# Attention layer 2 and score for two chunks at once in 64-column tiles, with the gated recurrence ten slots behind

### Which function is being tuned?

```python
hs = _gru(hist, gru_W, gru_U, gru_b)                      # 50 steps, 128 units
emb = concat([hs, news_b - hs, news_b, hs * news_b])
a = relu(emb @ att_W1 + att_b1)                           # 128 units
a = relu(a @ att_W2 + att_b2)                             # 64 units
ats = sigmoid(a @ att_W3 + att_b3)                        # one score per row and step
def au_step(h, xs):                                       # second recurrence
    u = sigmoid(xu_t + h @ au_Uu)
    r = sigmoid(xr_t + h @ au_Ur)
    c = tanh(xc_t + r * (h @ au_Uc))
    u_ = at_t * u
    return (1.0 - u_) * h + u_ * c
x = batchnorm(concat([h_final, news]))                    # then three dense layers
```

### What does the change do?

The second layer is computed once per step (four slots) for all four chunks, as two pairs. Each chunk of a pair has 64 output partitions of one bank. The score is one bank with four groups of 32 partitions; four of its rows are written to DRAM and read back to all partitions. The gated recurrence goes from 3 to 10 slots behind the GRU, and the state history from 4 to 12 places.

```diff
-B_SCORE, B_GR, B_GU = B_XH, B_R, B_Z
+B_SCORE, B_GR, B_GU = B_R, B_R, B_Z
+B_PAIR = (B_XH, B_A2)
-    LOOP_LO = 3 * NC
+    LAG = 10
+    HIST = 3 * NC
+    LOOP_LO = 4 * NC
-    LAST = ITEMS + 4
+    LAST = ITEMS + LAG + 1
+    TILED = 5
+    SCORED = TILED + NC
...
# sync engine
+            def spread_scores(scored, used, stored):
+                sp.wait_ge(s_ready, scored)
+                if used is not None:
+                    sp.wait_ge(gus_ready, used)
+                sp.dma_start(score_rows[:, :], s_rows[0:P:P // NC, :]).then_inc(rows_stored, 16)
+                sp.wait_ge(rows_stored, stored)
+                sp.dma_start(score[:, :, :], score_rows.partition_broadcast(P)).then_inc(score_landed, 16)
...
# GpSimd, slot
-                if has(low - 4):
-                    pool.wait_ge(score_ready, at(4))
+                if has(low - LAG - 1):
+                    pool.wait_ge(score_landed, landed(LAG + 1))
                     g.tensor_tensor(gus[:, k, :], gu[:, k, :], score[:, c, :], ALU.mult).then_inc(gus_ready, 1)
...
# ScalarE, slot
+            def relu_2(p, count):
+                act.wait_ge(a2_pe[p], count)
+                a.activation(ps[:, B_PAIR[p], :], ps[:, B_PAIR[p], :], ACT.Relu, bias=b_att2[:, 0:1]).then_inc(a2p_ready[p], NC)
+            def high_2(p, count):
+                act.wait_ge(a2p_ready[p], count)
+                a.activation(a2_hi[:, p, :], ps[:, B_PAIR[p], :], ACT.Copy).then_inc(a2hi_ready[p], NC)
...
-                if has(low - 3):
-                    a.activation(a2l[:, (low - 3) % 2, :], ps[H:P, B_A2, :], ACT.Copy).then_inc(a2l_ready, 1)
-                if has(low - 4):
-                    a.activation(score[:, (low - 4) % NC, :], ps[:, B_SCORE, :], ACT.Sigmoid,
+                if score_of(low - 1):
+                    a.activation(s_rows[:, :], ps[:, B_SCORE, :], ACT.Sigmoid,
+                if pairs_of(low - 1):
+                    relu_2(0, paired(s0 + (off - 1)))
+                    high_2(0, paired(s0 + (off - 1)))
...
-                    a.activation(a2[0:H, (low - 3) % 2, :], ps[0:H, B_A2, :], ACT.Relu).then_inc(a2hi_ready, 1)
...
# VectorE, slot
+            def low_2(p, count):
+                dve.wait_ge(a2hi_ready[p], count)
+                v.tensor_tensor(a2_lo[:, p, :], ps[:, B_PAIR[p], :], a2_hi[:, p, :], ALU.subtract).then_inc(a2lo_ready[p], NC)
...
-                    v.scalar_tensor_tensor(out=ps[0:H, B_A2, :], in0=ps[0:H, B_A2, :], scalar=b_att2[0:H, 0:1],
-                                           in1=a2l[:, (low - 3) % 2, :], op0=ALU.add, op1=ALU.add).then_inc(a2p_ready, 1)
-                    v.scalar_tensor_tensor(out=a2[H:P, k, :], in0=ps[0:H, B_A2, :], scalar=0.0,
-                                           in1=a2[0:H, k, :], op0=ALU.max, op1=ALU.subtract).then_inc(a2lo_ready, 1)
...
# TensorE
+            def scores(count):
+                for p in range(2):
+                    pe.wait_ge(a2lo_ready[p], count)
+                for part in (a2_hi, a2_lo):
+                    for p in range(2):
+                        done = m.matmul(ps[p * H:(p + 1) * H, B_SCORE, :], w3_pair[:, :], part[:, p, :],
+                                        start=part is a2_hi, stop=part is a2_lo)
+                done.then_inc(score_pe, NC)
+            def attention_2(p):
+                done = None
+                for w, a1 in ((w_hi, a1_hi), (w_lo, a1_hi), (w_hi, a1_lo)):
+                    for k in range(2):
+                        done = m.matmul(ps[k * H:(k + 1) * H, B_PAIR[p], :], w[:, A_2, 0:H], a1[:, 2 * p + k, :],
+                                        start=w is w_hi and a1 is a1_hi, stop=a1 is a1_lo)
+                done.then_inc(a2_pe[p], NC)
...
-                gated = has(low - 3)
+                gated = has(low - LAG)
...
-                    m.matmul(ps[:, B_A2, :], w2_sum[:, 0, :], a1[0], start=True, stop=False)
-                    m.matmul(ps[:, B_A2, :], w2_sum[:, 1, :], a1[1], start=False, stop=True).then_inc(a2_pe, 1)
-                    m.matmul(ps[:, B_SCORE, :], w3_sign[:, :], a2[:, (low - 3) % 2, :], start=True, stop=True).then_inc(score_pe, 1)
+                if score_of(low):
+                    if state:
+                        pe.wait_ge(gr_ready, late(LAG))
+                    scores(scored(s0 + off))
+                if pairs_of(low):
+                    pe.wait_ge(a1lo_ready, at(2))
+                    if has(low):
+                        pe.wait_ge(t2_ready, at(0))
+                    attention_2(0)
+                    if low > TILED:
+                        pe.wait_ge(a2lo_ready[1], paired(s0 + (off - NC)))
+                    attention_2(1)
```

More of the change, by code:

```diff
@@ L80, in rec_kernel, with pairs_of, score_of, paired @@
     ITEMS = NC * T
-    LOOP_LO = 3 * NC
+    LAG = 10
+    HIST = 3 * NC
+    LOOP_LO = 4 * NC
     LOOP_HI = ITEMS - NC
-    LAST = ITEMS + 4
+    LAST = ITEMS + LAG + 1
+    TILED = 5
+    SCORED = TILED + NC
     LOW_DVE = 2
     AHEAD = 2
+    assert (LOOP_HI - LOOP_LO) % HIST == 0
     def has(item):
         return 0 <= item < ITEMS
+    def pairs_of(low):
+        return low % NC == TILED % NC and has(low - TILED)
+    def score_of(low):
+        return (low % NC == SCORED % NC and 0 <= low - SCORED < ITEMS - NC) or low == LAST_SCORED
+    def paired(n):
+        return n - (TILED - NC)
+    def scored(n):
+        return ITEMS if isinstance(n, int) and n == LAST_SCORED else n - (SCORED - NC)
+    LAST_SCORED = ITEMS - NC + SCORED - 2
     with ExitStack() as ctx:
@@ L119, in rec_kernel @@
         h32 = sb("h32", [P, NC, CH])
[L120 to L121 removed]
+        h_hi = sb("h_hi", [P, HIST, CH], F16)
+        h_lo = sb("h_lo", [P, HIST, CH], F16)
         g32 = sb("g32", [P, NC, CH])
@@ L136, in rec_kernel @@
         hn_lo = sb("hn_lo", [P, 2, CH], F16)
[L137 to L140, removed]
+        a1_hi = sb("a1_hi", [P, NC, CH], F16)
+        a1_lo = sb("a1_lo", [P, NC, CH], F16)
+        a2_hi = sb("a2_hi", [P, 2, CH], F16)
+        a2_lo = sb("a2_lo", [P, 2, CH], F16)
+        s_rows = sb("s_rows", [P, CH])
+        score_rows = nc.dram_tensor("score_rows", (NC, CH), F32, kind="Internal").ap()
         gr = sb("gr", [P, 2, CH])
@@ L178, in rec_kernel @@
         a1_pe, a1p_ready, a1hi_ready, a1lo_ready = sem("a1_pe"), sem("a1p_ready"), sem("a1hi_ready"), sem("a1lo_ready")
-        a2_pe, a2l_ready, a2p_ready = sem("a2_pe"), sem("a2l_ready"), sem("a2p_ready")
-        a2hi_ready, a2lo_ready = sem("a2hi_ready"), sem("a2lo_ready")
-        score_pe, score_ready = sem("score_pe"), sem("score_ready")
+        a2_pe, a2p_ready = [sem(f"a2_pe{p}") for p in range(2)], [sem(f"a2p_ready{p}") for p in range(2)]
+        a2hi_ready, a2lo_ready = [sem(f"a2hi_ready{p}") for p in range(2)], [sem(f"a2lo_ready{p}") for p in range(2)]
+        score_pe, s_ready = sem("score_pe"), sem("s_ready")
+        rows_stored, score_landed = sem("rows_stored"), sem("score_landed")
         gr_pe, ghh_pe, gxh_pe, gu_pe = sem("gr_pe"), sem("ghh_pe"), sem("gxh_pe"), sem("gu_pe")
@@ L210, in _, with load_step @@
             sp.dma_start(p_rest[:, :], pack_rest).then_inc(rest_landed, 16)
-            with sp.Fori(1, T) as step:
-                for c in range(NC):
-                    sp.wait_ge(xlo_ready, 4 * step + (c - 3))
-                    load_x(step, c).then_inc(x_landed[c], 16)
+            def load_step(step, c):
+                sp.wait_ge(xlo_ready, 4 * step + (c - 3))
+                load_x(step, c).then_inc(x_landed[c], 16)
+            def spread_scores(scored, used, stored):
[5 more added lines that the diff above has]
+                sp.dma_start(score[:, :, :], score_rows.partition_broadcast(P)).then_inc(score_landed, 16)
+            for step in (1, 2):
+                for c in range(NC):
+                    load_step(step, c)
+            for c in range(NC):
+                load_step(3, c)
+                if c == 2:
+                    spread_scores(NC, None, 16)
+            with sp.Fori(4, T) as step:
+                for c in range(NC):
+                    load_step(step, c)
+                    if c == 2:
+                        spread_scores(4 * step - 8, NC * (step - 3), 16 * step - 32)
+            for step in range(T, T + 3):
+                spread_scores(4 * step - 8, 4 * step - 12, 16 * step - 32)
             sp.wait_ge(y_ready, NC)
@@ L243, in state_low @@
                 pool.wait_ge(hhi_ready, count)
-                g.tensor_tensor(h_lo[:, c, :], h32[:, c, :], h_hi[:, c, :], ALU.subtract).then_inc(hlo_ready, 1)
+                g.tensor_tensor(h_lo[:, item % HIST, :], h32[:, c, :], h_hi[:, item % HIST, :], ALU.subtract).then_inc(hlo_ready, 1)
             pool.wait_ge(xlo_ready, LOW_DVE)
@@ L260, in at, with landed @@
                     return s0 + (off - lag + 1)
-                if has(low - 7) and has(low - 7 + NC):
-                    c = (low - 7) % NC
-                    pool.wait_ge(ghi_ready, at(7))
+                def landed(lag):
```

(177 more changed lines are left out.)

54 lines of the change are left out of this document (24 added, 30 removed).

### Where does the old version spend its time?

One profiled execution on the slowest core, in us unless ns is written; L12 is line 12 of the kernel. 1 busy time (PEld: TensorE's weight loads), 2 busy tenths in 40 slices (PEclk: granted clock), 3 DMA queues, 4 the chain that ended last, 5 costly groups with the idle time before them and its releaser, 6 DMA issues.

```text
span 1990.6 us, 30288 instructions
## 1 busy us (share of the span) xinstructions
PE 1962.5 (99%) x8980; PEld 882.1 (44%) x8980; DVE 1709.0 (86%) x2658; ACT 1619.0 (81%) x2814; POOL 1641.4 (82%) x1396
## 2 busy tenths in 40 slices
PE   6899999999999999999999999999999999999998
PEld 2344444444444444444444444444444444444443
DVE  7998888888888888888888888888888888888886
ACT  6788888888888888888888888888888888888885
POOL 5788888888888888888888888888888888888882
PEclk9999999999999999999999999999999999999999
DMA  2000000000000000000000000000000000000000
GB/s 105 27 28 27 26 26 26 26 26 29 29 26 26 26 26 26 26 29 29 26 26 26 26 26 26 29 29 26 26 26 26 26 26 28 30 26 26 26 6 1
DMA packets 29538, 55.20 MB, mean 28 GB/s; under 512 B 3282, under 2 KB 3538, under 8 KB 29394
## 3 DMA queue, kind: packets, MB, share of 16 engines
q1 hardware_dynamic: 29522, 55.02, 8.0%
HBM read 55.00 MB, written 0.01 MB: 28 GB/s over the span
## 4 chain that ended last, share of the span: by engine, by line
PE 94%; DVE 3%; issue 1%; ACT 1%; POOL 1%; DMA 0%; SPq 0%; DVEq 0%; POOLq 0%
PE ps L705 29%; PE ps L707 29%; PE ps L706 29%; PE ps L839 2%; PE ps L840 2%; PE ps L849 2%; DVE ps L576 0%; DMA x<-in_xs 0%; DVE a L594 0%; DVE ps L566 0%; DVE g L585 0%; PE ps L899 0%; DVE bn_t L528 0%; POOL d L284 0%; PE ps L881 0%
## 5 line engine op out<-in xcount | busy, mean ns | idle before, releaser
L705 PE MATMUL ps<-h_hi,w_hi 128*128 128x512 f16 x1384 | 525.4, 380 | 6.5 <-DVE g L585 5.6
L706 PE MATMUL ps<-h_lo,w_hi 128*128 128x512 f16 x1384 | 525.1, 379 | 0.0
L707 PE MATMUL ps<-h_hi,w_lo 128*128 128x512 f16 x1384 | 525.0, 379 | 0.0
L238 POOL TENSOR_TENSOR hn_lo<-hn,hn_hi 128x512 f16<-128x512 f32 x200 | 233.1, 1165 | 214.9 <-ACT hn_hi L325 214.9
L232 POOL TENSOR_TENSOR hn<-h,news 128x512 f32<-128x512 f32 x200 | 255.7, 1278 | 85.1 <-DVE h L612 77.1
L393 ACT ACTIVATE r<-ps,b_zr 128x512 f32<-128x512 f32 x196 | 134.7, 687 | 201.5 <-PE ps L707 201.5
L274 POOL TENSOR_TENSOR gus<-gu,score 128x512 f32<-128x512 f32 x200 | 254.6, 1273 | 7.9 <-ACT score L379 7.9
L284 POOL TENSOR_TENSOR d<-h,hc 128x512 f32<-128x512 f32 x196 | 249.8, 1274 | 6.4 <-ACT hc L414 6.4
L509 DVE TENSOR_TENSOR ps<-c_news,ps 128x512 f32<-128x512 f32 x200 | 139.2, 696 | 114.3 <-PE ps L707 114.3
L244 POOL TENSOR_TENSOR h_lo<-h,h_hi 128x512 f16<-128x512 f32 x200 | 233.1, 1165 | 0.8 <-ACT h_hi L320 0.8
L265 POOL TENSOR_TENSOR g_lo<-g,g_hi 128x512 f16<-128x512 f32 x196 | 229.1, 1169 | 1.8 <-ACT g_hi L418 1.8
(11 more groups left out here) (122 smaller groups left out, 4232.0 us busy)
## 6 DMA issues: line engine op xcount, KB each, us to landing
x<-in_xs SPq DMA_DIRECT2D x200, 256.0 KB, 3.1
news<-in_xs SPq DMA_DIRECT2D x1, 1024.0 KB, 8.2
p_rest<-in_pack_rest SPq DMA_DIRECT2D x1, 776.0 KB, 9.5
p_att<-in_pack_att SPq DMA_DIRECT2D x1, 322.0 KB, 6.2
p_gru<-in_pack_gru SPq DMA_DIRECT2D x1, 195.0 KB, 2.4
p_state<-in_pack_state SPq DMA_DIRECT2D x1, 192.0 KB, 8.3
out_y<-c_news SPq DMA_DIRECT2D x1, 8.0 KB
```

The source lines that it names most:

```text
L238: g.tensor_tensor(hn_lo[:, k, :], hn[:, k, :], hn_hi[:, k, :], ALU.subtract).then_inc(hnlo_ready, 1)
L705: m.matmul(ps[:, bank, :], w_hi[:, w, :], hi, start=start, stop=False)
L706: m.matmul(ps[:, bank, :], w_hi[:, w, :], lo, start=False, stop=False)
L707: return m.matmul(ps[:, bank, :], w_lo[:, w, :], hi, start=False, stop=stop)
```

### How long did it take before?

| what | value |
|---|---|
| time, median of 3 runs | 1992.92 us (1992.02 to 1992.95) |
| span of the profiled execution (its own time) | 1990.6 us |
| TensorE busy | 1962.5 us, 99% |
| VectorE, ScalarE, GpSimd busy | 86%, 81%, 82% |
| granted TensorE clock over the span | 0.9 or more of full speed in every slice |
| one GpSimd operation on 128x512 | 1165 to 1278 ns |
| one ScalarE or VectorE operation on 128x512 | 0.59 to 0.75 us |
| chain that ended last | TensorE 94% of the span |
| the 1024 KB load of `news`, issue to landing | 8.2 us |
| one 256 KB load of `x` | 3.1 us |

### Faster or slower?

The kernel now needs 0.56% less time.

| | before | after |
|---|---|---|
| time, median of 4 runs | 1992.74 us (1992.02 to 1992.95) | 1981.47 us (1979.81 to 1983.26) |
| ratio | | 0.9944, 95% interval 0.9933 to 0.9956 |
| span of the profiled execution | 1990.6 us | 1980.4 us |
| TensorE busy | 1962.5 us | 1937.3 us |
| TensorE idle (span less busy) | 28.1 us | 43.1 us |

The kernel is 11.3 us faster, 0.56%, clearly outside the spread of the runs. TensorE works 25.2 us less and is idle 15.0 us more. VectorE and ScalarE lost 210 and 167 us of work, and none of that shows in the time, since TensorE set the pace before and still does.

The account below looks back on a forecast made before the run. TensorE was taken to bound the kernel: 130 us of matmuls removed, 86 us of narrow pairs and 16 us of entering and leaving added, -27 us; with +19 us at the ends, net -8 us, giving 1985 us, range 1965 to 2022.

Parts of the forecast that it names:

- faster: Whole kernel: the outcome given chance 0.52, against 0.18 for the same time and 0.30 for slower.
- The pairs run side by side: Narrow matmuls in every step: a pair on different partition halves costs one interval, 86 us added in all.
- The danger that the forecast called the strongest: Half-width pairs run one after the other: added work 173 us, time about 2072 us; chance one in six.
- Entering and leaving the narrow form: At both borders in each step: each exposes the matmul overlap, 0.16 us; 50 x 0.33 = 16 us.
- No steady stall: Middle: VectorE and ScalarE changes and the broadcast cause no steady stall; small ones, 0.5 us per step, would give 2010 us.
- The end: Seven more end slots: 3.9 us of matmuls against a 5.2 us gated circle, +9 us; a broadcast wait, +4.
- The start: Seven slots without gated part: GpSimd and waits 7.5 us against TensorE 5.5, +14, less 8 us already idle.
- -27 + 19: Net -8 us: -27 from fewer full matmuls, added narrow pairs and entering and leaving; +19 from the lag at both ends.

### Why was the prediction right, and which of its terms were off?

The prediction gave 1985 us and called "faster" the likeliest outcome; the time was 1981.47 us against 1992.74 us. The main cause is that TensorE, which is never idle in the middle of the kernel, needs 38.21 us for a step of four slots and not 38.85 us. Twelve full matmuls per step gave way to sixteen 64-column ones that run two at a time, so four intervals of 0.216 us are saved and 0.22 us goes for entering and leaving the narrow form. With the ten-slot lag but the old second layer the kernel took 2014.2 us, so the tiles bring 32.7 us and the lag that they need costs 21.9 us.

- **The pairs run side by side** (8 intervals per step, 86 us in all): right. With both matmuls of each second-layer pair on the same half of the partitions, which loses one chunk's result of each pair, and nothing else changed from a version that took 1981.7 us, the kernel took 2041.9 us. The danger that the forecast called the strongest, pairs that run one after the other, did not come about, but its size was right: 60 us for six of the eight pairs.
- **Entering and leaving the narrow form, 0.33 us per step**: the mechanism was right, the size too large. The trace shows 0.31 us in place of 0.22 at both borders and 0.01 to 0.03 us more behind each. With a second such place per step the kernel took 10.6 us longer, 0.21 us per step. The estimate took the whole overlap of a matmul, 0.16 us, as lost at each border; about 0.11 us is. This makes the gain of the middle 0.64 us per step where 0.54 was forecast. The Trainium skill, TensorEngine Tiling (Array Packing), Tiling Modes, says that a change of mode drains the engine and that different tiles run in parallel. The trace agrees with the second. Of the first it shows a pause at each border, shorter than a full drain would be by the lengths of the rows: the first narrow matmul starts 0.31 us after a full one whose row lasts 0.38 us (the profile models the ends).
- **No steady stall**: right. TensorE is busy 38.20 of 38.20 us in the middle. The 1 MB broadcast landed in 4.7 us (median) and added no wait of TensorE there.
- **The end, +9 us for seven slots with only the gated part and +4 us for a broadcast**: too much. The circle of the gated update (its products, tanh and the operations around it) took 4.51 us per slot and not 5.2, as its results show (time, length):

```profile
1942.87 0.69 DVE L646 TENSOR_TENSOR g<-g,ps 128x512 f32<-128x512 f32 x1
1947.39 0.69 DVE L646 TENSOR_TENSOR g<-g,ps 128x512 f32<-128x512 f32 x1
1951.90 0.69 DVE L646 TENSOR_TENSOR g<-g,ps 128x512 f32<-128x512 f32 x1
```

  Two waits for a broadcast are there as expected, 3.8 us on GpSimd together, but TensorE's idle time in the last stretch grew by only 4.2 us. With the lag alone, and no transfer of scores, the end grew by 31.2 us for 27.2 us of moved work, a loss of 4.0 us; with the change it grew by 32.3 us. So the transfer adds about 1 us at most.
- **The start, +14 us less 8 us that would be absorbed**: this is the step that failed. The forecast gave GpSimd's five operations and its waits 7.5 us in each of seven slots without the gated part, against 5.5 us of TensorE, and took the 8 us in which TensorE was idle there before, for VectorE's one-off work, as no longer counting. The start lost 18.3 us with the lag alone, three times the 6 us. In the kernel after such a slot took 8.54 us, one at low clock 8.85. This is the chain of waits in one of them, from state to state (start, length):

```profile
80.45 0.69 DVE h L668
81.24 1.27 DVE bn_t L589
82.90 0.62 DVE ps L570
83.56 0.47 issue
84.03 0.63 ACT hn_hi L372
84.73 1.16 POOL hn_lo L282
85.89 1.12 POOL h_lo L288
87.00 1.23 POOL d L331
88.26 0.71 DVE ps L660
88.99 0.69 DVE h L668
```

  Three of GpSimd's operations are in it, and ahead of them the copy `hn_hi`, which stands in ScalarE's queue behind `r` and `a_hi`. GpSimd waited 2.2 to 2.7 us for that copy. Over all 200 slots before that wait was 1.1 us on average, but the start of the kernel before had it at 2.05 and 2.54 us (59.04 and 70.23), which a forecast for the start could have used. VectorE's one-off work is in the chain too: `bn_t` delays `ps`, for which `a_hi` waits. So the idle time of TensorE that goes with it did not vanish, although VectorE fell from 19.29 to 11.70 us busy of 60 to 80. It is not the main part of a slot, either: the two slots that follow that work (107.35 to 115.37 to 123.40), with the first gated work in them, still took 8.02 us each, through GpSimd's `x_lo`, TensorE, `r` and `hn_hi`. TensorE's own work in such a slot is 26 intervals and a quarter of the 0.22 us, 5.7 us and not 5.5, so that even by its own terms the +14 was +13.

  The 18.3 us belong to the kernel with the old second layer, whose last operation on VectorE TensorE waited for there (18.8 us in ten waits from 20 to 130 us, against 4.3 us before). For the change itself an estimate is 17 us: 27.2 us of work moved out and 4.1 us fewer matmuls of the second layer and the score up to state 16, but a start only 13.9 us shorter. How the loss divides among the chains was not tried.
- **The clock** was not in the forecast at all. The granted clock of the first 100 us fell from 0.97 to 0.91. The rows from 20 to 100 us are mixtures of two levels, 1.2 and 2.4 GHz, and a fall came behind idle time of TensorE, as in these rows (us, then TensorE busy; the clock is the third figure from the end):

```profile
55.00:56.00 1.00, 0.00 (x0) 0.00 (x0) 0.93 (x4) 0.76 (x2) 0.00 (x0) 1.00 0.22 82
57.00:58.00 1.00, 0.97 (x3) 0.43 (x4) 1.00 (x2) 0.39 (x1) 0.00 (x0) 0.50 0.00 0
```

  Summed over 20 to 100 us, the rows give 20 x (0.17 + 0.08 + 0.09 + 0.09) = 8.6 us of full speed missing against 20 x (0.09 + 0.09) = 3.6 before (0.91 in 20 to 40 and in 60 to 80). The 5 us between them are not the price, as TensorE is not always what the chain waits for: the fall from 70 to 74 us, 1.7 us of full speed, made one slot 0.31 us longer than its neighbours. The four runs of this kernel give another measure: a span of 1978.0 us at a mean clock of 0.998 and of 1981.5 at 0.995, so 3.5 us for about 6 us missing, while the runs of the kernel before lie at 1989.8 to 1991.3 us for 0.998 to 1.000 in no such order. By that, an estimate, the clock is 3 to 5 us of the start's loss. The version with both matmuls on the same half had only 20 x 0.17 = 3.4 us missing there and reached the state of item 16 at 151.0 us, 1.3 us sooner, with 3.9 us more matmuls to do. The Trainium skill, TensorE: Matmul & The Clock Gate, HAM oscillation, tells of the same: idle gaps between bursts bring the half clock back. No run kept TensorE busy at the start, so that the idle time causes the fall was not tried.

In sum: -8 us forecast as -27 + 19; measured -32.7 + 21.9 = -10.8, against -11.3 for the change timed directly. The tiles brought about 6 us more and the lag cost 3 us more than forecast. That the 19 us came so near is luck: the start was 12 us dearer and the end 9 us cheaper than forecast, and the two errors nearly cancel.

### What carries over to other kernels?

Where TensorE is never idle, count its intervals: a matmul with 64 output columns costs as much as one with 128 unless another one writes the other half of the partitions, and then the two cost one. Gather the narrow ones in one place, since each place cost 0.2 us here. A deeper lag moves work from the start to the end; price both ends by the slowest circle that remains in a thin slot, through every engine's queue and with the waits of that part of the trace, and by the clock, because the ends took back two thirds of the gain here.

### What did the runs show of the hardware?

- Narrow matmuls on different halves did not keep the program's order. With three for the lower half and then three for the upper, the six still took three intervals (the fourth started with the first), 1981.74 us against 1981.47 with the halves in turns. With all six on one half each took an interval of its own, and the time was 2041.86 us. I had expected nine intervals per step for the second layer and measured six. The Trainium skill, TensorE: Matmul & The Clock Gate, The mechanism, says that matmuls start and end strictly in program order; this trace shows otherwise for the starts on two different halves, and the measurement decides. How far ahead one half can run was not tried.
- Two side by side gave the full factor of two: pairs started 0.216 us apart, like single full matmuls.
- A change between full and 64-column matmuls cost about 0.11 us in each direction at full clock, and a second place with both per step 0.21 us per step.
- One operation of two columns on VectorE, `bn_t`, took 1.25 us in the start of the kernel after, where its neighbours took 0.15 to 0.17 us. It began at 72.39, 0.03 us after GpSimd's `hn` multiply of 1.26 us, and so it was at 63.85 and 81.24. The same line of the program took 0.16 us at 55.80, when GpSimd was idle. Whether the two share something was not tried.
